# Column copies two chunks ahead, the row pass a slot earlier, five chunks ahead of the last stage

**Profile.** One profiled execution on the slowest core, in us unless ns is written; L12 is line 12 of the kernel. 1 busy time (PEld: TensorE's weight loads), 2 busy tenths in 40 slices (PEclk: granted clock), 3 DMA queues, 4 the chain that ended last, 5 costly groups with the idle time before them and its releaser, 6 DMA issues.

```text
span 3983.9 us, 143605 instructions
## 1 busy us (share of the span) xinstructions
PE 3680.3 (92%) x61812; PEld 3457.4 (87%) x61812; DVE 2461.6 (62%) x7599; ACT 2183.8 (55%) x4346; POOL 2051.4 (51%) x1742
## 2 busy tenths in 40 slices
PE   6989999799997999989999899997999979999899
PEld 6878988699886999869988799886999869998799
DVE  4566655676556765567655676557665566655665
ACT  4545665456654566545665356654566545665355
POOL 1247832578225772257722577225772357723577
PEclk9989999899998999879998799998999889998799
DMA  3332223222233222322232222332223222232221
GB/s 98 100 89 68 79 79 98 84 70 77 83 94 91 68 72 91 90 85 71 72 94 88 81 71 71 94 91 79 77 74 96 88 80 74 70 103 84 76 74 57
DMA packets 436599, 326.89 MB, mean 82 GB/s; under 512 B 24576, under 2 KB 435456, under 8 KB 435968
## 3 DMA queue, kind: packets, MB, share of 16 engines
q1 hardware_dynamic: 435968, 317.70, 26.5%
HBM read 212.75 MB, written 104.86 MB: 80 GB/s over the span
## 4 chain that ended last, share of the span: by engine, by line
PE 82%; DVE 8%; ACT 3%; issue 3%; POOL 3%; DMA 1%; SPq 0%; ACTq 0%; DVEq 0%; POOLq 0%
PE ps L515 41%; PE ps L615 15%; PE ps L538 13%; PE ps L551 9%; DVE probs L880 5%; PE ps L507 4%; POOL img L443 1%; DMA v_chunk<-v_rows 1%; ACT img L769 1%; POOL cols L438 1%; POOL act_t L465 1%; DVE h_t L869 0%; ACT act_t L773 0%; ACT img L715 0%; DVE bn L803 0%
## 5 line engine op out<-in xcount | busy, mean ns | idle before, releaser
L880 DVE TENSOR_TENSOR probs<-ps,decay 80x800 f32<-80x800 f32 x1024 | 966.8, 977 | 363.2 <-PE ps L538 362.4
L425 POOL TENSOR_TENSOR shared<-shared,v_bias 128x512 f32<-128x512 f32 x200 | 258.2, 1291 | 1009.6 <-ACT shared L726 1009.6
L465 POOL TENSOR_TENSOR act_t<-img,act_t 128x512 fp32r<-128x512 f32 x400 | 517.1, 1293 | 408.6 <-ACT act_t L773 389.6
L769 ACT ACTIVATE img<-ps,up_bias 128x256 f32<-128x256 f32 x800 | 332.2, 466 | 663.7 <-PE ps L515 663.7
L615 PE MATMUL ps<-w_down,act_t 128*128 128x256 f32 x4800 | 624.3, 286 | 30.2 <-POOL act_t L465 21.3
L515 PE MATMUL ps<-h_t,w_qkv 128*128 128x256 f32 x4800 | 648.7, 288 | 3.6 <-ACT img L715 2.5
L869 DVE TENSOR_TENSOR h_t<-ps,h_t 128x512 fp32r<-128x512 f32 x400 | 276.2, 690 | 563.8 <-ACT h_t L680 563.2
L615 PEld LDWEIGHTS ps<-w_down,act_t 128*128 128x128 f32 x4800 | 586.0, 191 | 44.0 <-ACT img L769 24.8
L515 PEld LDWEIGHTS ps<-h_t,w_qkv 128*128 128x128 f32 x4800 | 594.2, 191 | 24.5 <-issue 13.8
L515 PE MATMUL ps<-h_t,w_up 128*128 128x256 f32 x4800 | 613.6, 284 | 1.4 <-DVE h_t L869 1.2
L551 PE MATMUL ps<-probs,v_chunk 80*32 80x80 f32 x20480 | 553.0, 260 | 48.4 <-issue 19.8
(11 more groups left out here) (70 smaller groups left out, 4883.2 us busy)
## 6 DMA issues: line engine op xcount, KB each, us to landing
v_chunk<-v_rows SPq DMA_DIRECT2D x512, 200.0 KB, 2.9
img<-in_x SPq DMA_DIRECT2D x232, 256.0 KB, 2.8
v_rows<-shared SPq DMA_DIRECT2D x200, 256.0 KB, 2.3
out<-img SPq DMA_DIRECT2D x200, 256.0 KB, 2.1
shared<-in_x SPq DMA_DIRECT2D x168, 256.0 KB, 3.0
img<-in_L_conv_ffn_w SPq DMA_DIRECT2D x2, 512.0 KB, 7.8
img<-in_L_conv_qkv_w SPq DMA_DIRECT2D x1, 768.0 KB, 6.0
img<-in_L_conv_proj_w SPq DMA_DIRECT2D x1, 256.0 KB, 6.7
```

Source lines behind the costliest of these rows:

```text
L425: return pool.tensor_tensor(dst, src, row[:, :].unsqueeze(1).broadcast_to([P, T, C]), ALU.add)
L465: pool.tensor_tensor(act_t[:, 1, ks], act_f[:, ks], act_t[:, 0, ks].bitcast(F32), ALU.subtract).then_inc(act_lo[half], 1)
L769: last = act.activation(act_f[:, k], rot[half][:, i * STRIP:(i + 1) * STRIP], ACT.Gelu, bias=up_bias[:, k:k + 1])
L880: dve.tensor_tensor(probs[:, i % 2, heads].rearrange("p e (l n) -> p e l n", l=LINES), pairs[pair_slot(i, j)][:, :, 0:CH].rearrange("p e ( ...
```

**Starting point.**

| what | value |
|---|---|
| median of three runs | 3995.67 us (3971.26 to 4002.13) |
| the profiled execution, and its span | 3985.66 us, 3983.9 us |
| TensorE matmul busy | 3680.3 us (92%) |
| VectorE, ScalarE, GpSimd busy | 2461.6, 2183.8, 2051.4 us |
| mean granted TensorE clock | 0.942 of full speed |
| share of the chain that ended last | PE 82%, DVE 8%, ACT 3%, issue 3%, POOL 3%, DMA 1% |
| the chunks between the stages, third image | about 1173 to 1283 us |

**Computes.**

```python
h = layer_norm(x, ln1_g, ln1_b)
q, k, v = jnp.split(h @ qkv_w + qkv_b, 3, axis=-1)
qk_h = jnp.einsum('bnhwc,bnHwc->bnhHw', q, k) * decay_h[None, :, :, :, None]
out_h = jnp.einsum('bnhHw,bnHwc->bnhwc', qk_h, v)
qk_w = jnp.einsum('bnhwc,bnhWc->bnhwW', q, k) * decay_w[None, :, None, :, :]
out_w = jnp.einsum('bnhwW,bnhWc->bnhwc', qk_w, v)
x = x + ((out_h + out_w) * 0.5 @ proj_w + proj_b) * gamma
h = layer_norm(x, ln2_g, ln2_b)
x = x + jax.nn.gelu(h @ ffn_w1 + ffn_b1, approximate=False) @ ffn_w2 + ffn_b2
```

**Modification.**

`ROWS_LAG` goes from 4 to 3: each row chunk of the first stage runs one slot earlier, and chunk 12 joins them (its values follow right after that stage). Copies are issued for chunk i + 2 instead of i + 1. Chunks 51 and 52 move ahead of the last stage, and the turn of three pairs now lasts to chunk 52. GpSimd and ScalarE prepare strip 0 of the last stage among these chunks (at chunks 48 and 50), no longer behind them.

```diff
--- before.py
+++ after.py
@@ -59,7 +59,9 @@
     XBUF = 6
     LAG_T, LAG_DOWN = 2, 3
 
-    ROWS_LAG = 4
+    ROWS_LAG = 3
+
+    CHUNKS_AHEAD = 5
     C_SLOTS = STRIPS + LAG_DOWN
 
     CHAIN1, CHAIN2 = 3 + 3 * NEWTON_STEPS, 3 + 3 * NEWTON_STEPS
@@ -80,7 +82,7 @@
     def last_slot(i):
 
         needed = next(s for s in range(STRIPS) if last_chunk_of(min(s + 3, STRIPS - 1)) >= i)
-        return max(min(needed, i - last_chunk_of(3) - 1), -1)
+        return max(min(needed, i - CHUNKS_AHEAD), -1)
 
     A_SCORES = {}
     for i in range(CHUNKS):
@@ -89,7 +91,7 @@
             A_SCORES[rows_slot(i)] = i
     A_VALUES = {s + 1: i for s, i in A_SCORES.items()}
 
-    RING_FIRST = len(A_SCORES)
+    RING_FIRST, RING_END = len(A_SCORES), LAST_PASS + CHUNKS_AHEAD
     C_SCORES = {}
     for i in range(CHUNKS):
         if last_slot(i) >= 0:
@@ -97,12 +99,16 @@
             C_SCORES[last_slot(i)] = LAST_PASS + i
     C_VALUES = {s + 1: i for s, i in C_SCORES.items()}
     BEFORE_C = [LAST_PASS + i for i in range(CHUNKS) if last_slot(i) < 0]
+    assert len(BEFORE_C) == CHUNKS_AHEAD
     C_VALUES[0] = BEFORE_C[-1]
     BETWEEN = list(range(RING_FIRST, LAST_PASS)) + BEFORE_C
 
     ON_ACT, ON_POOL = "scalar", "gpsimd"
     COPIES = {i: (ON_ACT if i % 3 == 2 else ON_POOL, ON_ACT) if i < 2 * CHUNKS else
               (ON_POOL, ON_ACT if i % 2 else ON_POOL) for i in range(FIRST_COL, LAST_PASS)}
+
+    FIRST_STRIP_AT = LAST_PASS + last_chunk_of(0) + 2
+    assert FIRST_STRIP_AT in BEFORE_C
 
     PENDING = [RING_FIRST - 1] if STRIPS in A_VALUES else []
     assert max(C_VALUES) < STRIPS
@@ -236,15 +242,18 @@
 
         def pair_slot(i, j):
 
-            return (2 * (i - RING_FIRST) + j) % 3 if RING_FIRST <= i < LAST_PASS else j
+            return (2 * (i - RING_FIRST) + j) % 3 if RING_FIRST <= i < RING_END else j
 
         def slot_users(i):
 
             mine = {pair_slot(i, 0), pair_slot(i, 1)}
             return max((2 * e + j for e in range(i) for j in range(2) if pair_slot(e, j) in mine), default=None)
 
+
+        LAST_OF_SLOT2 = max(2 * i + j for i in range(RING_FIRST, RING_END) for j in range(2) if pair_slot(i, j) == 2)
+
         def o_bank(i):
-            return t_bank if RING_FIRST <= i < LAST_PASS and i % 2 else o_one
+            return t_bank if RING_FIRST <= i < RING_END and i % 2 else o_one
 
         def summed(i):
             return i // CHUNKS % 2 == 1
@@ -443,14 +452,20 @@
                     pool.tensor_tensor(lines(ret, i), by_line(o_part[i % 2]), lines(ret, i),
                                        ALU.add).then_inc(o_summed, 1)
 
+            def add_proj_bias(b, u):
+                pool.wait_ge(x2_in[u % XBUF], nth(b, u, XBUF, STRIPS))
+                add_row(x2[:, u % XBUF], x2[:, u % XBUF], proj_bias).then_inc(xb_done, 1)
+
+            def low_of_ret(b, u):
+                pool.wait_ge(ret_hi, strip_no(b, u) + 1)
+                pool.tensor_tensor(ret_t[:, 1], tokens(ret, u), ret_t[:, 0].bitcast(F32),
+                                   ALU.subtract).then_inc(ret_lo, 1)
+
             def c_slot(b, s):
                 u = s + 1
                 if in_image(u):
-                    pool.wait_ge(x2_in[u % XBUF], nth(b, u, XBUF, STRIPS))
-                    add_row(x2[:, u % XBUF], x2[:, u % XBUF], proj_bias).then_inc(xb_done, 1)
-                    pool.wait_ge(ret_hi, strip_no(b, u) + 1)
-                    pool.tensor_tensor(ret_t[:, 1], tokens(ret, u), ret_t[:, 0].bitcast(F32),
-                                       ALU.subtract).then_inc(ret_lo, 1)
+                    add_proj_bias(b, u)
+                    low_of_ret(b, u)
                 u = s - LAG_T
                 if in_image(u):
 
@@ -469,10 +484,13 @@
                 for s in range(2, STRIPS + 1):
                     a_slot(b, s)
                 for i in BETWEEN:
-                    copy_columns(b, i + 1)
+                    copy_columns(b, i + 2)
                     if i > RING_FIRST:
                         add_direction(b, i - 1)
-                c_slot(b, -1)
+                    if i == LAST_PASS:
+                        add_proj_bias(b, 0)
+                    if i == FIRST_STRIP_AT:
+                        low_of_ret(b, 0)
                 last_stage(b, more, a_slot, c_slot)
 
             for s in range(2):
@@ -543,7 +561,7 @@
                 pe.wait_ge(v_in[i % VBUF], nth(b, i, VBUF, CHUNKS_IMG))
                 if i:
 
-                    pe.wait_ge(o_taken, chunk_no(b, i) - (1 if RING_FIRST < i <= LAST_PASS else 0))
+                    pe.wait_ge(o_taken, chunk_no(b, i) - (1 if RING_FIRST < i < RING_END else 0))
                 pe.wait_ge(probs_done, (chunk_no(b, i) + 1) * 2)
                 o = o_bank(i)
                 for l in range(LINES):
@@ -622,6 +640,9 @@
             def c_slot(b, s, more):
                 if in_image(s):
                     pe.wait_ge(ret_lo, strip_no(b, s) + 1)
+                    if s == 0:
+
+                        pe.wait_ge(probs_done, b * 2 * CHUNKS_IMG + LAST_OF_SLOT2 + 1)
                     if s >= 3:
                         pe.wait_ge(gelu_done, up_no(b, s - 3, 0) + 1)
                     elif s:
@@ -637,7 +658,7 @@
                     if u:
                         pe.wait_ge(lo_done, t_no(b, 1, u - 1) + 1)
                     else:
-                        pe.wait_ge(o_taken, chunk_no(b, LAST_PASS))
+                        pe.wait_ge(o_taken, chunk_no(b, RING_END))
                     transposes(norm2[:, u % 3])
                 if s in C_VALUES:
                     values(b, C_VALUES[s])
@@ -663,9 +684,11 @@
             def image(b, more):
                 for s in range(2, STRIPS):
                     a_slot(b, s)
+                for i in PENDING:
+                    values(b, i)
                 for i in BETWEEN:
                     scores(b, i)
-                    if i > RING_FIRST or PENDING:
+                    if i > RING_FIRST:
                         values(b, i - 1)
                 last_stage(b, more, a_slot, lambda b, s: c_slot(b, s, more))
 
@@ -777,10 +800,11 @@
                 for s in range(2, STRIPS + 1):
                     a_slot(b, s)
                 for i in BETWEEN:
-                    copy_columns(b, i + 1)
-                    if i > RING_FIRST or PENDING:
+                    copy_columns(b, i + 2)
+                    if i > RING_FIRST:
                         store(b, i - 1)
-                high_of_ret(b, 0)
+                    if i == FIRST_STRIP_AT:
+                        high_of_ret(b, 0)
                 last_stage(b, more, a_slot, c_slot)
 
             act.wait_ge(setup_ready, 1)
```

**Predicted.** Between the projections and the last stage TensorE is the chain, paced by VectorE's products and other engines' copies. Terms sum to about 9 us an image, 72 of 3995.67; with some swallowed, forecast 3930 us, range 3885 to 3985.

**Outcome.** Run time went down by 2.7%.

The changed kernel took 3882.17 us (3879.66 to 3890.96, four runs) against 3993.84 us of the kernel before beside it; the ratio is 0.9733, 95% interval 0.969 to 0.9776. A second comparison on another occasion gave 3888.2 us against 3990.08, ratio 0.9746 (0.9721 to 0.9771).

The account below looks back on a forecast made before the run.

Parts of the forecast that it names:

- The step that failed: Whole sum: TensorE's issue gaps and half-clock stretches may swallow some of the 72 us; no separate size given.
- three slow chunks: Old chunks ahead of the first projection: each loses about 0.9 us in the ring, from a 1.18 us wait.
- Gaps in which TensorE waits for nothing that the profile shows: TensorE's issue gaps: they may swallow some of the summed gain; no separate size given.
- The column copies: Column chunks between the stages: copies leave TensorE's path, 0.45 us in about ten of 32, 4 to 5 us an image.
- The start of the stretch: First value product after the V projections: one row chunk finishes without its late V load, saving 1 to 2 us an image.
- The start of the last stage: Before the first projection: a 4.17 us gap goes and three chunks speed up, 6 us; projection perhaps 1 us shorter.
- the two chunks moved out: Chunks moved from the last stage, 1.87 us each there, 2.1 to 3.05 between the stages: plus 0.5 to 2.4 us.
- The rival by which the kernel would have become slower: Between the stages: whole denser stretch at half clock, 2 to 3 us an image lost, 4015 us; chance of slower 0.03.

**Why the prediction was right in its direction and too small.**

Forecast were 3930 us, range 3885 to 3985, faster by over 1% with 0.75; measured 3882.17 and, in a second comparison, 3888.2. The direction was right, and the time lies at the lower edge, the first median 3 us under it. The forecast of 66 us was too small against 112.

The main cause of the outcome: the three parts of the change (column copies two chunks ahead, row chunks a slot earlier, five chunks and the preparation of strip 0 ahead of the last stage) take waits out of TensorE's path, above all around the start of the last stage and in the first column pass, and with fewer pauses its clock stays at full for longer. With the same 61812 matmuls, time in matmuls fell by 55.4 us and idle time by 48.3 us. Half-clock time between the stages fell from 49.5 to 26.7 us an image. A chunk takes 2.06 us at full clock, where TensorE waits for VectorE's products, and 3.05 at half clock, where it has no pause. At this price 22.8 us less at half clock are about 7.4 us an image, 59 in all. That is a rough estimate: where useless matmuls in two waits took 10.8 us off the time at half clock, the stretch became 1.5 us shorter and not the 3.5 of this price.

- The step that failed: the forecast let half-clock stretches swallow some of the sum. Its terms at their middles came to about 11 us an image (nearer 12, since a gap of 4.17 us and three slow chunks at 0.9 make 6.9, where 6 was put); they were put at 9, or 72 us, and cut to 66. Measured one by one the three parts gave 68 us, close to that; the rest came only with parts together. Half-clock stretches swallowed nothing, they became shorter, and the clock added to the waits: 55.4 us in matmul time beside the 48.3 of idle time. That it is a cause, and not only the shadow of shorter waits, was shown by filling the first of the kernel's two long waits, and the second in part, with useless matmuls: no wait was removed, the granted clock rose from 0.941 to 0.9515, and the kernel became 15 us faster (0.43%, interval 0.26 to 0.59). Runs of the kernel before differ in the same way: 4003.14 us at 0.935, 3958.89 at 0.953; a line through its 34 runs gives 18.5 us for each 0.01.
- Gaps in which TensorE waits for nothing that the profile shows were also expected to swallow some, rightly: they grew from 35.7 to 63.5 us in scores and values. They go with the copies: 55.8 to 63.5 us in the four profiles with copies two chunks ahead, 35.7 to 41.6 in five with one ahead (21.6 with extra matmuls in every chunk). What fills them stays open.
- The column copies: expected 4 to 5 us an image from waits. With that part alone the kernel took 3954.55 us against 3982.97, 28 us or 3.6 an image. The size was nearly right by luck, not by the mechanism: in its profile the waits for products and copies fell by 22.5 us in all, but the gaps just named grew by 23.8; idle time fell by 3.9 us and matmul time by 29.5. The copies had been in the way in the first column pass (44.1 to 40.2 us); in the second little was to be had (42.8 to 41.9).
- The start of the stretch: 1 to 2 us an image expected from one row chunk that no longer waits for its V. With the row chunks a slot earlier and nothing else the kernel gained 0.01% (minus 0.21 to plus 0.23), so this step missed. The next chunk can wait in its place, 2.54 us in the image looked at against 2.17 for the first chunk before, and the clock falls behind that wait as before. Beside the other parts the rows are worth about 0.6%: without them the whole took 3913.56 us, ratio 0.9801 against 0.9733 and 0.9746.
- The start of the last stage: the 4.17 us gap ahead of the first projection and the slow chunks there, less the two chunks moved out, came to 3.6 to 6.5 us an image. With this part alone the kernel took 3941.57 us against 3982.97, 41 us less or 5.2 an image, and its profile has 29.7 us less wait of the first projections. This step held.
- The rival by which the kernel would have become slower, a denser stretch that runs at half clock throughout, did not come about: half-clock time in that stretch fell. It was no fancy: with three extra matmuls ahead of each chunk's scores the clock did stay down, and the kernel took 4167.74 us.

Why the parts are worth more together: alone (copies, rows, last stage) their granted clocks moved by plus 0.008, minus 0.0035 and plus 0.003 against the kernel before beside them, together by 0.025 in the second comparison. At 18.5 us for each 0.01 the excess of 0.0175 is worth 32 us, an estimate, and one that carries the line past the 0.953 where its runs end; the parts' 68 us and the whole's 102 differ by 34. So the excess fits the clock, which no run shows by itself. Why the level rises more when all three are in is open.

The Trainium skill, "TensorE: Matmul & The Clock Gate", "A second HAM failure mode: psum-queue depth-cycling", tells of a kernel whose short idles between groups of matmuls make the clock swing between its two levels. The trace of the kernel before agrees on the falls: in the 5 us before each of the 37 falls between the stages and ahead of the MLP TensorE had been idle for 1.92 us on average, before the rises for 0.34; the mean of these stretches is 1.0 in 5 us.

**What to carry to other kernels.**

When a stretch has full- and half-clock parts, price a removed wait twice: its own length, and what the clock does behind it. Split span into matmul time and idle time of the same number of matmuls, before and after; that gives a first idea from the page alone, no more, as a pause that half clock hid shows as idle time at full clock. Test each part alone and each left out, since a part that is worth nothing alone can be worth 0.6% beside others.

**What the runs showed of the hardware.**

A busy TensorE did not of itself bring the clock back here. With three extra matmuls ahead of the scores of a chunk, TensorE was busy for 100.00 of 100 us in 2149 small matmuls, and the clock stayed at 0.50 (1.2 GHz) until the last stage's 128x256 matmuls ran. And 272 useless matmuls in a whole launch, placed where the engine would have paused, made a kernel 0.43% faster (0.26 to 0.59).
